# Feed-forward steps in another order on ScalarE, VectorE and GpSimd

**Trace summary.** How to read it: one execution, slowest core, us unless ns; L and a number is a source line. 1 busy time by engine, 2 the same in 40 slices (tenths; PEclk the granted TensorE clock), 3 DMA queues, 4 the chain that set the end, 5 groups by cost and what they waited for, 6 DMA issues and landing times.

```text
span 646.2 us, 10107 instructions
## 1 busy us (share of the span) xinstructions
PE 548.3 (85%) x3616; PEld 403.1 (62%) x3616; DVE 552.3 (85%) x806; ACT 510.7 (79%) x752; POOL 464.5 (72%) x175
## 2 busy tenths in 40 slices
PE   5666587579999999999899889998779988988974
PEld 2232246479999999989899779973334433433421
DVE  3978596699999999999999999987888888798760
ACT  1549597799999999989999789968775775675751
POOL 1966066099999899999999989965365465455551
PEclk9959759699999999999999989999998999999988
DMA  8873036011211463127331283434253244243242
GB/s 296 338 321 135 34 138 226 30 50 52 66 53 63 97 166 100 51 64 173 95 94 60 80 221 123 123 107 66 41 99 73 58 97 75 57 91 81 61 95 65
DMA packets 67732, 69.67 MB, mean 108 GB/s; under 512 B 47234, under 2 KB 47234, under 8 KB 65508
## 3 DMA queue, kind: packets, MB, share of 16 engines
q1 hardware_dynamic: 65572, 64.84, 33.7%
q0 software_dynamic: 2112, 4.19, 3.9%
HBM read 50.02 MB, written 8.52 MB: 91 GB/s over the span
## 4 chain that ended last, share of the span: by engine, by line
POOL 25%; ACT 20%; issue 19%; PE 15%; DVE 13%; DMA 5%; SPq 3%; POOLq 0%; DVEq 0%; ACTq 0%
POOL arena L424 12%; POOL arena L458 10%; ACT arena L608 8%; ACT arena L604 6%; PE ps L1062 3%; PE ps L1046 3%; POOL arena L468 3%; DVE arena L781 3%; DMA arena<-c_rows 2%; DMA arena<-w_all 2%; DVE arena L734 2%; SPq L242 2%; DVE arena L731 2%; PE ps L934 2%; DVE arena L869 2%
## 5 line engine op out<-in xcount | busy, mean ns | idle before, releaser
L424 POOL TENSOR_TENSOR arena<-arena 128x2048 f32<-128x2048 f32 x63 | 286.6, 4604 | 27.6 <-DVE arena L781 25.0
L781 DVE TENSOR_TENSOR_SCAN arena<-arena,ps 128x512 f32<-128x512 f32 x256 | 287.2, 1195 | 7.3 <-PE ps L1049 4.3
L608 ACT ACTIVATE arena<-arena,a_neg 128x512 f32<-128x512 f32 x256 | 165.0, 709 | 9.1 <-DVE arena L781 9.0
L1062 PE MATMUL ps<-ident,arena 128*128 128x128 f32 x1024 | 155.0, 274 | 6.8 <-POOL arena L424 3.5
L1062 PEld LDWEIGHTS ps<-ident,arena 128*128 128x128 f32 x1024 | 120.0, 141 | 10.9 <-POOL arena L424 6.7
L1095 PE MATMUL ps<-arena 128*128 128x512 bf16 x512 | 114.0, 379 | 3.9 <-DVE arena L869 3.4
L604 ACT ACTIVATE arena<-arena,bT 128x512 f32<-128x512 f32 x160 | 101.9, 708 | 6.0 <-DVE a_neg L771 4.6
L1046 PE MATMUL ps<-arena 128*128 128x128 f32 x768 | 103.6, 279 | 3.5 <-DVE arena L781 3.4
L1049 PE MATMUL ps<-ident,arena 128*128 128x128 f32 x640 | 97.6, 277 | 8.8 <-ACT arena L604 6.4
L1046 PEld LDWEIGHTS ps<-arena 128*128 128x128 f32 x768 | 94.8, 195 | 5.2 <-ACT arena L604 3.4
L458 POOL TENSOR_TENSOR arena<-arena 128x1024 f32<-128x1024 f32 x32 | 77.4, 2418 | 25.4 <-DVE arena L869 25.4
(11 more groups left out here) (91 smaller groups left out, 595.9 us busy)
## 6 DMA issues: line engine op xcount, KB each, us to landing
arena<-w_all SPq DMA_DIRECT2D x16, 1024.0 KB, 7.7
arena<-c_rows SPq DMA_DIRECT2D x64, 256.0 KB, 3.2
arena<-x SPq DMA_DIRECT2D x4, 1024.0 KB, 10.7
w_ternary<-arena SPq DMA_DIRECT2D x8, 512.0 KB, 3.1
arena<-w_ternary SPq DMA_DIRECT2D x8, 512.0 KB, 5.0
arena<-x POOLq DMA_DIRECT2D x4, 1024.0 KB, 9.5
out<-arena SPq DMA_DIRECT2D x16, 256.0 KB, 2.3
arena<-ctx_t SPq DMA_DIRECT2D x2, 1024.0 KB, 8.6
```

The lines of the kernel that those rows point to most:

```text
L424: nc.gpsimd.tensor_tensor(hs[:, k % RING, :, :], hs[:, k % RING, :, :], c_bc[:, s:s + 1, :].to_broadcast([P, KE, L]), ALU.mult).then_inc(S ...
L608: nc.scalar.activation(dA[:, s, i, :], delta_u[:, b, 0, i, :], ACT.Exp, scale=a_neg[:, i, n:n + 1]).then_inc(S["dA_ready"], 1)
L781: nc.vector.tensor_tensor_scan(out=hs[:, k % RING, i, :], data0=dA[:, k % 2, i, :], data1=ps[:, 4 + i, :], initial=0.0, op0=ALU.mult, op1= ...
L1062: last = mm(ps[:, c, i * P:(i + 1) * P], hs[:, k % RING, i, c * P:(c + 1) * P], ident[:], start=(n == 0 and i == 0), stop=(n == DS - 1), i ...
```

**Starting point.**

| what | value |
| --- | --- |
| time, median of 3 runs | 650.7 us (650.14 to 650.77) |
| the profiled execution, time / span of the core | 648.16 us / 646.2 us |
| busy over the span: PE, DVE, ACT, POOL | 548.3, 552.3, 510.7, 464.5 us |
| mean granted TensorE clock | 0.947 |
| feed-forward, from its first silu to the end of the span | 433.1 to 646.2 us |
| one tile in its middle (524.9 to 537.0 us) | PE 10.63, DVE 10.57, ACT 8.29, POOL 6.84 us busy |

**Reference program.**

```python
def activation_quant(x):                      # one scale for each row
    s = 127 / clip(max(abs(x), axis=-1), 1e-5)
    return clip(round(x * s), -128, 127) / s
def weight_quant(w):                          # one scale for each matrix
    s = 1.0 / clip(mean(abs(w)), 1e-5)
    return clip(round(w * s), -1, 1) / s
def bit_linear(x, w): return activation_quant(x) @ weight_quant(w).T
def ffn(x):                                   # x: 4 x 512 rows of 512, inner width 2048
    h = silu(bit_linear(x, w_gate)) * bit_linear(x, w_up)
    return bit_linear(rms_norm(h, ln_weight), w_down)
x = x + mixer(ctx, layernorm(x), ...)         # 16 scans for each of 4 batches
x = x + ffn(layernorm(x))
```

**Modification.** On VectorE `scale_rows`, which worked out the scale of x's row and that of h interleaved, is split: `scale_hidden` runs first, then `scale_row`. The 512-wide clip `cut_x` moves from the end of the iteration to directly behind the 2048-wide clip. On ScalarE `round_x` moves ahead of the fourth silu, and the scaling and cutting of w_down's blocks 2 and 3 are placed at other points of iterations 0 and 1. On GpSimd the second `weigh` moves ahead of the addition.

```diff
--- before.py
+++ after.py
@@ -463,12 +463,12 @@
                     power(EARLY + t + 1, 0 if tile(t + 3) else 1, 2 if tile(t - 1) else 1)
                 if tile(t):
                     weigh(t, t % 2, 0)
+                if tile(t):
+                    weigh(t, t % 2, 1)
                 if tile(t - 2):
                     pool.wait_ge(S["down_scaled"], t - 1)
                     nc.gpsimd.tensor_tensor(o_s[:, t % 2, :], o_s[:, t % 2, :], x_all[:, t - 2, :],
                                             ALU.add).then_inc(S["fin_done"], 1)
-                if tile(t):
-                    weigh(t, t % 2, 1)
 
 
         @block.scalar
@@ -640,6 +640,7 @@
             for n in range(2):
                 scale_down(n)
                 cut_down(n)
+            scale_down(2)
             def silu(t, j):
                 i = t * 4 + j
                 hold(act, "g_psum", i + 1, "h_ready", i - 1)
@@ -650,6 +651,8 @@
                 s = t % 2
                 if tile(t):
                     silu(t, 0)
+                if t == 0:
+                    cut_down(2)
                 if tile(t - 1):
                     hold(act, "h_ready", t * 4, "ssq_ready", t - 1)
                     nc.scalar.activation(sq_out, h2[:, 1 - s, :], ACT.Square,
@@ -657,23 +660,19 @@
                 if tile(t):
                     silu(t, 1)
                 if t == 0:
-                    scale_down(2)
-                    cut_down(2)
+                    scale_down(3)
                 if tile(t):
                     silu(t, 2)
-                if t < 2:
-                    if t == 0:
-                        scale_down(3)
-                    else:
-                        cut_down(3)
+                if t == 1:
+                    cut_down(3)
                 if tile(t - 1):
                     hold(act, "aq_ready", t)
                     nc.scalar.activation(p2[:, 1 - s, :], p2[:, 1 - s, :], ACT.Identity, bias=magic[:],
                                          scale=aq[:, t - 1:t]).then_inc(S["tq_ready"], 1)
+                if tile(t + 2) and t + 2 >= EARLY:
+                    round_x(t + 2)
                 if tile(t):
                     silu(t, 3)
-                if tile(t + 2) and t + 2 >= EARLY:
-                    round_x(t + 2)
                 if tile(t + 3):
                     norm(t + 3)
                 if tile(t - 2):
@@ -814,42 +813,32 @@
                 nc.vector.tensor_scalar(bia[:], mv[:, 0:1], rstd2[:, 0:1], -1.0, ALU.mult,
                                         ALU.mult).then_inc(S["bias_ready"], 1)
 
-            def scale_rows(x, h):
-
-
+            def scale_hidden(h):
+                one = slice(h, h + 1)
+                dve.wait_ge(S["rstd_ready"], EARLY + h + 2)
                 own.wait()
-                if x is not None:
-                    dve.wait_ge(S["xn_ready"], x + 1)
-                    own.done(nc.vector.tensor_reduce(out=am[:], in_=xn(x), axis=AX.X, op=ALU.max,
-                                                     apply_absolute_value=True))
-                if h is not None:
-                    one = slice(h, h + 1)
-                    dve.wait_ge(S["rstd_ready"], EARLY + h + 2)
-                    own.done(nc.vector.tensor_scalar(crm[:, one], rstd2[:, 1:2], scales[:, h, 1:2], None, ALU.mult))
-                    own.done(nc.vector.tensor_scalar(amax[:, one], half_max[:, 0:1], half_max[:, 1:2], None, ALU.max))
+                own.done(nc.vector.tensor_scalar(crm[:, one], rstd2[:, 1:2], scales[:, h, 1:2], None, ALU.mult))
+                own.done(nc.vector.tensor_scalar(amax[:, one], half_max[:, 0:1], half_max[:, 1:2], None, ALU.max))
                 own.wait()
-                if x is not None:
-                    own.done(nc.vector.tensor_scalar(am[:], am[:], Q_EPS, None, ALU.max))
-                if h is not None:
-                    own.done(nc.vector.tensor_scalar(mx[:, one], amax[:, one], crm[:, one], Q_EPS, ALU.mult, ALU.max))
+                step(nc.vector.tensor_scalar(mx[:, one], amax[:, one], crm[:, one], Q_EPS, ALU.mult, ALU.max))
+                step(nc.vector.reciprocal(aq[:, one], mx[:, one]))
+                nc.vector.tensor_scalar(aq[:, one], aq[:, one], crm[:, one], 127.0, ALU.mult,
+                                        ALU.mult).then_inc(S["aq_ready"], 1)
+                own.done(nc.vector.tensor_scalar(dsc[:, one], mx[:, one], 1.0 / 127.0, wmean[:, 2:3], ALU.mult,
+                                                 ALU.mult))
+
+            def scale_row(x):
                 own.wait()
-                if h is not None:
-                    own.done(nc.vector.reciprocal(aq[:, one], mx[:, one]))
-                if x is not None:
-                    own.done(nc.vector.reciprocal(s1[:], am[:]))
+                dve.wait_ge(S["xn_ready"], x + 1)
+                step(nc.vector.tensor_reduce(out=am[:], in_=xn(x), axis=AX.X, op=ALU.max, apply_absolute_value=True))
+                step(nc.vector.tensor_scalar(am[:], am[:], Q_EPS, None, ALU.max))
+                own.done(nc.vector.reciprocal(s1[:], am[:]))
+                for w in range(2):
+                    own.done(nc.vector.tensor_scalar(scales[:, x, w:w + 1], wmean[:, w:w + 1], am[:], 1.0 / 127.0,
+                                                     ALU.mult, ALU.mult))
                 own.wait()
-                if h is not None:
-                    nc.vector.tensor_scalar(aq[:, one], aq[:, one], crm[:, one], 127.0, ALU.mult,
-                                            ALU.mult).then_inc(S["aq_ready"], 1)
-                if x is not None:
-                    own.done(nc.vector.tensor_scalar(s1[:], s1[:], 127.0, None, ALU.mult))
-                    for w in range(2):
-                        own.done(nc.vector.tensor_scalar(scales[:, x, w:w + 1], wmean[:, w:w + 1], am[:], 1.0 / 127.0,
-                                                         ALU.mult, ALU.mult))
-                if h is not None:
-                    own.done(nc.vector.tensor_scalar(dsc[:, one], mx[:, one], 1.0 / 127.0, wmean[:, 2:3], ALU.mult,
-                                                     ALU.mult))
-                own.wait()
+                step(nc.vector.tensor_scalar(s1[:], s1[:], 127.0, None, ALU.mult))
+                dve.sem_inc(S["s1_ready"], 1)
 
             def cut_x(t):
                 dve.wait_ge(S["x_rounded"], t + 1)
@@ -874,8 +863,7 @@
                     scan(b * DS + n)
                     t = n // 4
                     if b == NB - 1 and n % 4 == 0 and t > 0:
-                        scale_rows(t - 1, None)
-                        dve.sem_inc(S["s1_ready"], 1)
+                        scale_row(t - 1)
                     if b == NB - 1 and n % 4 == 0 and t < EARLY:
                         variance(t, None)
                     if b == NB - 1 and n % 4 == 2 and t < EARLY:
@@ -902,10 +890,10 @@
                 if tile(t):
                     gated_up(t, 1)
                 x_row = t + 2 if tile(t + 2) and t + 2 >= EARLY else None
-                if tile(t - 1) or x_row is not None:
-                    scale_rows(x_row, t - 1 if tile(t - 1) else None)
+                if tile(t - 1):
+                    scale_hidden(t - 1)
                 if x_row is not None:
-                    dve.sem_inc(S["s1_ready"], 1)
+                    scale_row(x_row)
                 if tile(t + 3):
                     bias(EARLY + t + 1)
                 if tile(t):
@@ -915,11 +903,11 @@
                     hold(dve, qT_done[1 - s], (t - 1) // 2 * 16)
                     nc.vector.tensor_scalar(q2[:, 1 - s, :], p2[:, 1 - s, :], MAGIC, 127.0, ALU.subtract,
                                             ALU.min).then_inc(S["q_ready"], 1)
+                if x_row is not None:
+                    cut_x(x_row)
                 if tile(t):
                     gated_up(t, 3)
                     biggest(t, 0)
-                if x_row is not None:
-                    cut_x(x_row)
 
 
         @block.tensor
```

**Forecast.** The prediction took a loop through VectorE to bound the feed-forward tile; 14 us over twelve tiles, about 3 at the start and 0.5 in the last two gave -17 us: 633.5 us, between 629 and 641.

**After the run.** Faster: a run takes 3.2% less time than it did.

The changed kernel takes 629.6 us (median of 4 runs, 627.7 to 630.1), the kernel before 650.4 us (4 runs): ratio 0.9677, 95% interval 0.9654 to 0.9700. The profiled executions have spans of 625.9 and 646.2 us, and all of the difference lies in the feed-forward: its first silu starts at 433.1 us in both.

A forecast was written before the change was run, and what follows sets the result against it.

The forecast's parts named there:

- The clip's collision with GpSimd: Feed-forward tile, VectorE: the narrow clip, moved behind the wide clip to where GpSimd waits, saves about 0.9 us.
- Second weighing ahead of the addition: Feed-forward tile, GpSimd: the second weighing leaves the path, so VectorE's last maximum stops waiting for it: -0.4 us.
- Scale of h ahead of x's maximum: Feed-forward tile, VectorE: the scale of h no longer has x's maximum, about 0.6 us, ahead of it: -0.6 us.
- serial small steps ahead of the wide clip: Feed-forward tile, VectorE: x's scale now delays the third product and wide clip, which had 0.78 us spare: +0.5 to +0.6 us.
- The tile: One ordinary feed-forward tile: about -1.2 us, to 10.8 to 10.9 us; over twelve such tiles 14 us.
- less slack for the chain behind the last product: Feed-forward tile: the last product comes later, leaving its chain of square and weighing less slack; no size given.
- TensorE's 10.63 busy us: Feed-forward tile: TensorE's busy 10.63 us stops any gain beyond a tile of 10.8 to 10.9 us.
- its way to a slower kernel: Feed-forward: back-to-back transfers delay the down product and next gate; VectorE's serial chain costs 0.3 us a tile: 655 us, slower 0.03.
- The start: Start of the feed-forward: scaling and cutting two w_down blocks move into ScalarE's idle time: about -3 us.
- The tail: Last two feed-forward tiles, which have no x row: 0.5 us gained together.

**Why the prediction was right, and where it fell short.**

**Main cause.** The feed-forward tile was a loop through VectorE in which that engine stood still for 1.21 us (0.78 for ScalarE's rounding, 0.43 for GpSimd's weighing) and sat for another 0.86 us in a 512-wide clip that GpSimd held up. The reordering takes all of this out for about 0.5 us of extra small steps, and an ordinary tile, from one scale of h to the next, falls from 12.03 to 10.61 us. The twelve tiles of the middle, with two longer ones in either kernel, make up 17.9 of the 20.3 us between the two spans. With the clip alone put back the tile was 11.78 us and the kernel took 640.3 us (629.6 with the whole change); with the addition alone put back ahead of the weighing 11.13 and 637.4 us; with the two scales interleaved again 11.32 and 636.1 us. ScalarE's rounding of x's row ahead of the fourth silu was never undone or made alone, so its share is not shown.

**The clip's collision with GpSimd: right in mechanism and size.** The prediction gave -0.9 us. The clip took 0.42 us where GpSimd was idle, and until 0.28 us after the end of GpSimd's running operation where it was not: 1.28 us behind the addition, 1.67 us behind the weighing. The order of the start decides. The kernel before had, in one overlong tile, the two the other way round, and its timeline shows it:

```profile
493.49 0.42 DVE L858 TENSOR_SCALAR arena<-arena 128x512 bf16<-128x512 f32 x1
493.56 1.47 POOL L468 TENSOR_TENSOR arena<-arena 128x512 f32<-128x512 f32 x1 [4.82 <-ACT arena L682]
```

Here the clip was first and ran its 0.42 us, and the addition showed 1.47 us instead of 1.27. The Trainium skill, page "SBUF — State Buffer", section "Who interferes with whom", states a rule for this: VectorE and GpSimd share a pair of ports, a `tensor_scalar` that runs in a two-port mode takes the pair as an exclusive lock, and whoever issues first keeps it for the whole instruction. The traces agree with that rule both ways round. They also agree with what the same section states of `tensor_reduce`, that it does not contend: all 32 of the 1024-wide maxima of the changed kernel took 1.21 to 1.22 us, beside a running GpSimd operation as well.

**Second weighing ahead of the addition: right.** The prediction had -0.4 us; put back, it cost 0.52 us.

**Scale of h ahead of x's maximum: right in direction, its net too small.** The prediction had 0.6 us gained and 0.5 to 0.6 us lost to serial small steps ahead of the wide clip, so about nothing. The steps themselves are longer by what it said: from the end of the product before the scales to the bias VectorE needs 2.82 us instead of 2.30. But measured from start to start, that product to the scale went from 2.12 to 1.41 us, and the scale to the wide clip only from 2.38 to 2.74 us, as the clip had stood waiting there before: -0.71 and +0.36 us. With the interleaving alone put back the tile was 0.71 us longer, and VectorE waited 0.78 us for ScalarE's rounded row and 0.32 us for its sum of squares: with the other parts in place the loop through ScalarE is then the longer one, and what delays the scale delays all.

**The parts don't add up.** Undoing each of the three costs 1.17, 0.52 and 0.71 us, together 2.40, though the change gives 1.42. With the clip's move alone made in the kernel before, only 0.18 us a tile were left: VectorE then waited longer for GpSimd (0.67 instead of 0.43 us) and for ScalarE, whose rounding of x's row came just in time for the clip and whose sum of squares came 0.18 us late. With the weighing's move alone made there, the tile grew by 0.12 us, as the clip then met a longer GpSimd operation. Each wall that goes leaves the next one standing close behind it.

**The tile: mis-sized by 0.2 us, for the most part in the adding up.** The prediction wrote -1.2 us and a tile of 10.8 to 10.9 us; it came to 10.61. Its own terms, -0.9 for the clip, -0.4 for the weighing, -0.6 and +0.5 to +0.6 for the scales, add up to -1.3 to -1.4 us; what it held against them, less slack for the chain behind the last product, it named without a price. Measured from start to start on VectorE the account closes: -0.86 us from the narrow clip to the next product (1.20 to 0.34), -0.29 ahead of the last maximum (0.64 to 0.35), -0.71 and +0.36 around the scale, and +0.08 in the small steps of the sum of squares make -1.42 us. The +0.08 is the lost slack: the first of these steps now starts 0.02 us after ScalarE has read the sum out. So the term that was mis-sized is the price ahead of the wide clip, 0.36 instead of 0.5 to 0.6 us.

The prediction also said that TensorE's 10.63 busy us would stop more. That did no harm but was read wrongly: the window held 51 matrix products, and a tile has 48. In the timeline of the kernel after, the 16 down products start 3.47 us ahead of the next ones (510.32 to 513.79), 0.217 us each, so a tile needs about 10.4 us of TensorE, an estimate from these two rows. That is near enough to matter in some tiles: two of the twelve took 11.30 and 11.39 us, and in them the fourth silu waited 0.57 and 0.68 us for its gate product. The prediction had named this, transfers that delay the down product until the next gate comes late, as its way to a slower kernel. But the change did not bring it: the transfers ahead of these two tiles landed 5.7 and 5.9 us after their issue, and the kernel before has the same pair, 5.2 and 5.7 us, ahead of its tiles of 12.88 and 13.38 us. The median landing is 4.4 us after and 4.3 before, so issuing the two transfers back to back did not delay this one to speak of.

**The start: right in the trace.** The prediction had -3 us; the stretch to the first scale shrank by 3.26 us, and with w_down's blocks put back alone 2.56 of them were gone. In the timed runs that put-back made no difference that can be told (628.4 us against 629.6), so what the part is worth in the whole kernel is open.

**The tail: missed, small.** The prediction had -0.5 us for the last two tiles; the last three distances gave 0.22 us. The stretch behind them, for which it had no term, grew by 1.12 us, because the last down product, with nothing beside it, ran 6.38 instead of 5.14 us, in a stretch with a granted clock of 0.68 instead of 0.88.

In all, -17 us was forecast and -20.8 us measured between the medians (-20.3 between the spans). The excess lies in the twelve tiles, 17.9 us where 14 were forecast: 3.0 us of it in the ordinary tile, 0.9 in the overlong ones and the edges.

**What to carry to other kernels.**

When an engine's loop has several small waits, look for what else fills the room as soon as one goes: here two reorderings gained 0.18 and lost 0.12 us a tile by themselves, and gained 0.71 together (12.03 against 11.32 us, with x's rounding on ScalarE moved as well, and w_down's blocks, which act on the start). A short VectorE operation whose duration in the rows varies (0.42, 1.28, 1.67 us for one shape) is being held up; find a place for it where GpSimd is known to wait, such as directly ahead of the instruction that releases GpSimd. A window's busy time bounds a stage only if it is divided by the work that one unit needs. And before a forecast is written down, add up its terms once more: here they gave 0.1 to 0.2 us a tile more than the sum that was used.

**What the runs showed of the hardware.**

- A VectorE clip of 128x512 float32 to bfloat16, started while GpSimd ran a tensor operation, ended 0.28 us after that operation in the three places read for it: 531.22 after 530.94 in the kernel before, 529.06 after 528.78 with the clip alone put back, 532.92 after 532.64 with the weighing alone moved.
- In the kernel before the two overlong tiles go with a lower granted clock. From 482 to 485 us TensorE was busy for 0.61 us, as it waited for a transposed row, and from 485 to 490 us it had 0.66 of its clock; ahead of the second overlong tile it waited 2.91 us for the row, and its clock from 545 to 550 us read 0.74. Windows of the kernel before:

```profile
482.00:485.00 3.00, 0.61 (x3) 0.21 (x3) 2.50 (x8) 2.24 (x4) 3.00 (x2) 1.00 1.11 161
485.00:490.00 5.00, 5.00 (x17) 1.94 (x16) 4.10 (x16) 1.99 (x1) 2.47 (x2) 0.66 0.08 30
```

In the kernel after, TensorE's waits for the transposed rows stayed at or under 1.5 us (2.9 before) in the middle of the feed-forward and its granted clock read 1.00 throughout. Part of the gain beyond the ordinary tile comes from there: the two overlong tiles exceed the ordinary one by 2.2 us before and by 1.5 us after. That the lower clock made them longer is argued from these rows; no run changed the clock alone.
